# Routing weights copied by ScalarE and multiplied on GpSimd, a second input buffer, and a new order of all engines in a two-layer cross-attention and mixture-of-experts kernel

**Profile.** How to read it: one execution, slowest core, us unless ns; L and a number is a source line. 1 busy time by engine, 2 the same in 40 slices (tenths; PEclk the granted TensorE clock), 3 DMA queues, 4 the chain that set the end, 5 groups by cost and what they waited for, 6 DMA issues and landing times.

```text
span 272.4 us, 5602 instructions
## 1 busy us (share of the span) xinstructions
PE 251.5 (92%) x2053; PEld 172.1 (63%) x2053; DVE 198.7 (73%) x529; ACT 172.0 (63%) x323; POOL 78.0 (29%) x94
## 2 busy tenths in 40 slices
PE   8999999898999899979998999889999998899894
PEld 6645666534776577536785776456865776577584
DVE  2539678966676899986768899975878988714473
ACT  1666752684966748887757768878657581573530
POOL 8049812105356021108632211055450220001000
PEclk9999999977999999999999999999999999999999
DMA  5500165250000490260003800630005314300001
GB/s 142 241 0 0 49 188 86 109 124 0 2 4 0 129 193 2 113 136 24 2 1 116 192 13 2 196 74 2 4 35 149 51 60 122 89 4 2 0 0 39
DMA packets 15258, 18.36 MB, mean 67 GB/s; under 512 B 1152, under 2 KB 9344, under 8 KB 15232
## 3 DMA queue, kind: packets, MB, share of 16 engines
q1 hardware_dynamic: 15232, 18.02, 25.0%
HBM read 10.67 MB, written 7.34 MB: 66 GB/s over the span
## 4 chain that ended last, share of the span: by engine, by line
PE 54%; issue 15%; DVE 14%; ACT 10%; POOL 3%; DMA 2%; SPq 0%; POOLq 0%; ACTq 0%
PE psA L1413 5%; PE psD L1593 4%; PE psO L1689 4%; PE psA L1369 3%; PE psA L1423 3%; PE psO L1435 2%; DVE E L967 2%; PE psD L1352 2%; PE psC L1640 2%; ACT lnx L551 2%; ACT Qm L577 2%; PE psA L1357 2%; DMA ctx<-in_ctx 2%; DVE hrec L964 2%; PE psA L1448 2%
## 5 line engine op out<-in xcount | busy, mean ns | idle before, releaser
L483 POOL TENSOR_TENSOR hs<-E 128x512 f32<-128x512 f32 x16 | 21.9, 1367 | 61.3 <-ACT E L593 61.3
L1352 PE MATMUL psD<-onesr 128*128 128x512 f32 x97 | 31.8, 452 | 1.0 <-POOL onesr L443 1.0
L956 DVE TENSOR_REDUCE negM<-psA 128x128 fp32r<-128x1024 f32 x14 | 17.1, 1224 | 16.4 <-PE psA L1413 14.7
L463 POOL TENSOR_TENSOR lnrs<-lnve,nhalf 128x2 f32<-128x2 f32 x16 | 11.7, 733 | 55.0 <-DVE lnve L922 55.0
L704 ACT ACTIVATE E<-psC 128x1024 f32<-128x1024 f32 x16 | 16.5, 1028 | 15.1 <-PE psC L1577 14.9
L1352 PEld LDWEIGHTS psD<-onesr 128*128 128x128 f32 x97 | 18.7, 207 | 6.8 <-issue 2.9
L1689 PE MATMUL psO<-pack,hid 128*128 128x128 f32 x160 | 21.3, 277 | 0.0
L1689 PEld LDWEIGHTS psO<-pack,hid 128*128 128x128 f32 x160 | 20.0, 191 | 1.5 <-DVE hid L1138 0.7
L967 DVE TENSOR_TENSOR E<-E,hrec 128x1024 f32<-128x1024 f32 x16 | 19.8, 1240 | 0.5
L1413 PE MATMUL psA<-Qm,Kg 64*128 64x512 f32 x56 | 16.3, 660 | 3.2 <-ACT Kg L571 2.2
L1036 DVE TENSOR_REDUCE negM<-psC 128x8 f32<-128x1024 f32 x14 | 17.0, 1218 | 2.8 <-PE psC L1539 2.8
(11 more groups left out here) (232 smaller groups left out, 637.7 us busy)
## 6 DMA issues: line engine op xcount, KB each, us to landing
KS<-k_stack SPq DMA_DIRECT2D x8, 384.0 KB, 5.9
QS<-q_stack SPq DMA_DIRECT2D x12, 192.0 KB
k_stack<-Kh SPq DMA_DIRECT2D x8, 256.0 KB, 2.9
q_stack<-Qh SPq DMA_DIRECT2D x6, 256.0 KB, 2.3
xin<-in_x SPq DMA_DIRECT2D x4, 256.0 KB, 4.5
ctx<-in_ctx SPq DMA_DIRECT2D x4, 256.0 KB, 4.2
k_stack<-Kl SPq DMA_DIRECT2D x4, 256.0 KB, 2.2
out<-y SPq DMA_DIRECT2D x4, 256.0 KB, 4.2
```

Source lines behind the costliest of these rows:

```text
L483: p.tensor_tensor(hs[:, 0:4], e[:, 0:4], e[:, 4:8], ALU.add).then_inc(hs_step, 1)
L956: v.tensor_reduce(negM0[:], scores0(g, b)[:, :].rearrange("p (h q) -> p q h", h=H0), AX.X, ALU.max, negate=True).then_inc(m0_ready, 1)
L1352: t.matmul(ps, onesr[:], onesr[:].unsqueeze(1).to_broadcast([128, 4, 128]), start=True, stop=True)
```

**Starting point.**

| | before |
|---|---|
| time, median of 3 (lowest to highest) | 274.12 us (273.18 to 275.82) |
| the profiled execution's own time | 274.32 us |
| span of the profiled execution | 272.4 us |
| TensorE matmul busy | 251.5 us (92%) |
| TensorE weight load busy | 172.1 us (63%) |
| VectorE busy | 198.7 us (73%) |
| ScalarE busy | 172.0 us (63%) |
| GpSimd busy | 78.0 us (29%) |
| mean granted TensorE clock | 0.987 of full speed |

**Reference program.**

```python
x = x + attn0(layernorm(x), ctx)    # 8 heads of 16; softmax over the HEADS (axis 1), not over the keys
x = x + ffn0(layernorm(x))          # both sides rounded to int8 steps by absmax, one 128x128 product
x = x + attn1(layernorm(x), ctx)    # 16 heads of 8, key mask, softmax over the keys, biases
# the last step: 8 experts (64 wide), top 6 of 8 by softmax of a router, and a shared expert (128 wide)
scores = softmax(x @ router_w)
topk_w, topk_idx = top_k(scores, 6)
f_all = einsum('tef,efd->ted', silu(x @ w_gate) * (x @ w_up), w_down)
y = sum(take_along_axis(f_all, topk_idx) * topk_w) + silu(x @ ws_gate) * (x @ ws_up) @ ws_down
x = x + y
```

**Change tried.** The product with the routing weights leaves VectorE. ScalarE first copies each block of weights from PSUM into one of two new SBUF tiles `wc`, and GpSimd multiplies `sg` by it into `hid`; TensorE's down product waits for a new semaphore `weighed`. The input has two buffers, so the load of group g + 1 is issued a group earlier, and the steps of the first layer norm and of the first transposes of group g + 1 stand at the end of the stage before. The lists of all five queues are in another order, and the numbers of `spin` matmuls differ; the `both` stage has none any more. The diff is cut: the lists of `stage_a`, part of those of `both` and `stage_c`, and the declarations are left out.

```diff
         @block.sync
         def _(sp):
             def load_x(g):
-                if g > 0:
+                if g > 1:
                     for h in range(2):
-                        sp.wait_ge(full[f"A{h}"], upto(g - 1, f"O0p{h}"))
-                sp.dma_start(xin[:], x_d[bass.ts(g, GB)].rearrange("b t d -> t b d")).then_inc(s_x, 16)
+                        sp.wait_ge(full[f"A{h}"], upto(g - 2, f"O0p{h}"))
+                sp.dma_start(xin[g % 2][:], x_d[bass.ts(g, GB)].rearrange("b t d -> t b d")).then_inc(s_x[g % 2], 16)
 
             def load_ctx(g):
                 if g > 0:
...
+                if i == 0:
+                    wait(pool, ln[0]["out"], g)
+                    wait(pool, ln[0]["out2"], min(g, 1))
...
+            def c2_weigh(m, i):
+
+                n, bU, use = NB * m + i, bank_of(m, f"U{i}"), f"W{i - 1}"
+                pool.wait_ge(drained[bank_of(m, use)], upto(m, use))
+                pool.wait_ge(drained[bU], upto(m, f"U{i}"))
+                if i >= 2:
+                    pool.wait_ge(down_done, n - 1)
+                elif m > 0:
+                    pool.wait_ge(down_done, n - 2)
+                p.tensor_tensor(hid[i % 2][:], sg[i % 2][:], wc[i % 2][:], ALU.mult).then_inc(weighed, 1)
...
+            def both(g):
+                m = g - 1
+                if has_next(g):
+                    rstd(0, g + 1)
+                fills(g)
+                headsum(g, 1)
+                headsum(g, 2)
+                rstd(3, m)
                 headsum(g, 3)
                 rstd_half(1, g, 0)
-
-            def both(g):
-                m = g - 1
-                rstd_half(1, m, 1)
-                rstd_half(2, m, 0)
-                rstd_half(2, m, 1)
-                rstd(0, g)
-                headsum(g, 0)
-                bias_residual(m)
-                headsum(g, 1)
-                headsum(g, 2)
-                fills(g)
-                headsum(g, 3)
+                rstd_half(1, g, 1)
+                rstd_half(2, g, 0)
+                c2_weigh(m, 1)
+                c2_weigh(m, 2)
+                rstd_half(2, g, 1)
+                c2_weigh(m, 3)
+                c2_weigh(m, 4)
+                bias_residual(g)
+                if has_next(g):
+                    headsum(g + 1, 0)
...
             def normalize(i, src, g):
                 act.wait_ge(ln[i]["shift"], g + 1)
+                if i == 0:
+                    wait(act, full["A0"], prev(g, "lnT0"))
                 for b in range(GB if i == 0 and g > 0 else GB // 2):
                     ins = a.activation(lnx[i][:, b], src[:, b], ACT.Identity, bias=lnnm[i][:, b:b + 1],
                                        scale=lnrs[i][:, b:b + 1])
                 ins.then_inc(ln[i]["out"], 1)
 
             def a1_ln(g):
-                act.wait_ge(s_x, 16 * g + 16)
-                normalize(0, xin, g)
+                act.wait_ge(s_x[g % 2], 16 * (g // 2) + 16)
+                normalize(0, xin[g % 2], g)
 
...
+            def c2_wcopy(m, i):
+
+                use = f"W{i - 1}"
+                wfull(use, m)
+                wait(act, weighed, NC * m + i - 2)
+                bW = bank_of(m, use)
+                a.copy(wc[i % 2][:], bank[bW]).then_inc(drained[bW], 1)
+
             def c2_silu(m, i):
                 wfull(f"G{i}", m)
 
-                if i >= 2:
-                    last = "U0" if i == 2 else f"W{i - 3}"
-                    act.wait_ge(drained[bank_of(m, last)], upto(m, last))
+                if i == 0:
+                    wait(act, weighed, NC * m)
+                elif i == 2:
+                    act.wait_ge(drained[bank_of(m, "U0")], upto(m, "U0"))
+                elif i > 2:
+                    act.wait_ge(weighed, NC * m + i - 2)
                 bG = bank_of(m, f"G{i}")
                 a.activation(sg[i % 2][:], bank[bG], ACT.Silu).then_inc(drained[bG], 1)
...
+                c2_exp(m)
+                normalize_half(1, x1, g, 0)
+                a3_v1(g)
+                a3_o0(g, 1)
+                warm_silu()
+                c2_silu(m, 0)
+                a3_qT(g, 0)
+                c2_silu(m, 1)
+                a3_x1(g, 1)
+                c2_silu(m, 2)
+                c2_w(m)
+                normalize_half(1, x1, g, 1)
+                a3_km(g)
+                c2_wcopy(m, 1)
+                normalize_half(2, x2, g, 0)
+                a3_qT(g, 1)
+                c2_wcopy(m, 2)
+                a3_t2(g, 0)
+                c2_silu(m, 3)
+                c2_wcopy(m, 3)
+                a3_q1(g, 0)
+                if has_next(g):
+                    a1_diag(g + 1)
+                c2_silu(m, 4)
+                a3_q1_low(g, 0)
+                normalize_half(2, x2, g, 1)
+                c2_wcopy(m, 4)
+                a3_t2(g, 1)
+                if has_next(g):
+                    a1_ln(g + 1)
+                a3_q1(g, 1)
+                a3_q1_low(g, 1)
+                if has_next(g):
+                    a1_t(g + 1)
+                warm_exp()
+                if has_next(g):
+                    a1_tc(g + 1)
...
-            def c2_weigh(m, i):
-
-                n, bU = NB * m + i, bank_of(m, f"U{i}")
-                wfull(f"W{i - 1}", m)
-                dve.wait_ge(drained[bU], upto(m, f"U{i}"))
-                if i >= 2:
-                    dve.wait_ge(down_done, n - 1)
-                bW = bank_of(m, f"W{i - 1}")
-                v.tensor_tensor(hid[i % 2][:], sg[i % 2][:], bank[bW], ALU.mult).then_inc(drained[bW], 1)
...
                 b_max(m, 6)
+                b_max(m, 7)
                 a2_max(g, 0)
-                b_max(m, 7)
-                a3_sums(m)
                 b_mx(m)
                 a2_max(g, 1)
+                if has_next(g):
+                    a1_stats(g + 1)
                 a2_norm(g, 0)
                 a2_max(g, 2)
+                c2_rec(m, 0)
                 a2_norm(g, 1)
-                a2_max(g, 3)
-                c2_rec(m, 0)
-                a2_norm(g, 2)
                 c2_rec(m, 1)
                 c2_stats(m, 0)
+                a2_max(g, 3)
+                if has_next(g):
+                    normalize(0, xin[(g + 1) % 2], g + 1)
                 c2_stats(m, 1)
+                normalize(3, x3, m)
+                a2_norm(g, 2)
+                c2_t(m)
                 a3_stats1(g, 0)
-                normalize(3, x3, m)
                 a2_norm(g, 3)
-                c2_t(m)
+                c2_soft(m)
                 normalize_half(1, x1, g, 0)
+                c2_topk(m)
                 a3_quant(g, 0)
-                c2_soft(m)
-                c2_topk(m)
-                a3_x2(g, 0)
                 c2_keep(m)
                 a3_stats1(g, 1)
                 c2_hidden(m, 0)
+                a3_x2(g, 0)
+                normalize_half(1, x1, g, 1)
                 a3_stats2(g, 0)
-                normalize_half(1, x1, g, 1)
                 c2_w(m)
                 a3_quant(g, 1)
+                normalize_half(2, x2, g, 0)
                 c2_hidden(m, 1)
-                normalize_half(2, x2, g, 0)
-                c2_weigh(m, 1)
+                c2_hidden(m, 2)
                 a3_x2(g, 1)
-                c2_hidden(m, 2)
                 a3_stats2(g, 1)
-                c2_weigh(m, 2)
                 c2_hidden(m, 3)
                 normalize_half(2, x2, g, 1)
-                c2_weigh(m, 3)
-                if has_next(g):
-                    a1_stats(g + 1)
                 c2_hidden(m, 4)
-                c2_weigh(m, 4)
-                if has_next(g):
-                    normalize(0, xin, g + 1)
                 b_max(g, 0)
+                a3_sums(g)
                 b_max(g, 1)
                 c2_out(m)
...
-                    wdrained(f"W{i - 1}", m)
+                    pe.wait_ge(weighed, NC * m + i)
...
             def both(g):
                 m = g - 1
+                a3_q1_split(m, 1)
                 b_scores(m, 2)
                 a1_t(g)
                 b_scores(m, 3)
                 a1_tc(g)
+                b_scores(m, 4)
                 a1_q(g)
-                b_scores(m, 4)
+                b_scores(m, 5)
                 a1_k(g)
-                b_scores(m, 5)
                 b_scores(m, 6)
+                b_scores(m, 7)
                 a2_scores(g, 0)
                 a1_v(g)
-                b_scores(m, 7)
+                b_turn(m)
                 a2_bias(g, 0)
-                b_turn(m)
-                a2_scores(g, 1)
                 c1_scores(m, 0)
                 c1_scores(m, 1)
-                a2_bias(g, 1)
+                a2_scores(g, 1)
                 c1_scores(m, 2)
                 c1_scores(m, 3)
                 c1_av(m, 0)
-                a2_scores(g, 2)
                 c1_scores(m, 4)
                 c1_scores(m, 5)
-                a2_av(g, 0)
-                a2_bias(g, 2)
+                a2_bias(g, 1)
                 c1_av(m, 1)
                 c1_scores(m, 6)
-                a2_scores(g, 3)
                 c1_scores(m, 7)
```

(133 more changed lines are left out.)

237 lines of the change are left out of this document (87 added, 150 removed).

**Estimate beforehand.** TensorE sets the time, its matmuls filling 251.5 of 272.4 us; 4.5 us (stage starts) + 1.2 (stage middles) - 0.8 (last weighing) = 4.9 us less, 269.2 us, with 8 chances in 10 between 264.5 and 275.0 us.

**Effect.** The kernel now needs 4.6% more time.

The changed kernel takes 286.67 us, the median of four runs (284.51 to 289.71), against 274.39 us for the kernel before, which was run once more beside it. The ratio is 1.0458, with a 95% interval of 1.0379 to 1.0537: it is slower by 4.6%, 12.3 us between the medians. The profiled execution took 284.51 us and its span is 282.7 us, 10.3 us more than before. The runs of one kernel spread more than usual here, because the mean granted clock differs from run to run (0.963 to 0.974 after); the ratios leave disturbed runs out.

What follows compares the result with a forecast made beforehand.

Steps and rivals of the forecast that it cites:

- The starts of the middle stages: Start of each `both` stage: earlier layer norm and transposes cut TensorE's idle time, 1.5 us back at three starts, 4.5 us.
- The middle of the stages: Middle of a stage, 1.11 us idle (140 to 153 us): with spins dropped, 0.4 us back three times, 1.2 us.
- The ends: First start, at a clock of 0.86, left as it is; last stage loses only the weighing's 0.8 us.
- The weighing: VectorE's 0.683 us becomes about 1.37 us on GpSimd: off TensorE's path in `both` stages, 0.8 us lost in the last.
- The way to the other side that I named: Two GpSimd weighings delay the second half's layer-norm root; TensorE waits 2 us in three stages, starts gain nothing: 278.9 us.

**Why the prediction was wrong.**

I forecast 269.2 us, a gain of 4.9 us, and gave 0.14 to a kernel slower by over 1%. It took 286.67 us, 12.3 us more than before.

**The main cause is the new order of the engines' lists at the two ends.** Of the 10.3 us by which the profiled span grew, 4.0 us lie in the start and 4.0 us in the last stage's attention part; the three middle stages together are only 1.5 us longer, the last stage's experts 0.8 us. With nothing but the lists of before put back at the two ends (the first steps of the program, and the attention part of the last stage) the ratio to the kernel before falls from 1.046 to 1.024: about 6 of the 12 us. A second pair of kernels that differ in these lists alone took 285.05 and 279.98 us. Moving the multiplication back to VectorE in the new lists gave nothing back.

At the start TensorE now wants the transposes of the layer norm first, whose input is ready at 8.7 us, and idles 2.52 us for them. The context, transposed at 6.8 us in the kernel before, comes behind. ScalarE loads its table (1.28 us) only when the layer norm's statistics are there, at 6.5 us, not at 0.7 us. Then the clock is at 0.50. The first attention scores come at 17.5 us, not at 14.2 us. With 13 more filler matmuls at the start the clock stayed at 1.00 and they still came at 16.4 us, so here most of the loss is waiting. In the last stage it is mostly the clock: TensorE idles 1.1 us more than before up to the router's input, the clock goes to 0.50, and the router's input comes 4.0 us later. In the changed kernel with nothing but the load of the stacked keys issued earlier, TensorE idled no longer than before in this part, the mean clock was 0.79, and the part took 5.7 us more than in the kernel before.

**The other half has no cause that an experiment shows.** With the ends put back, the span is still 6.3 us longer: 1.9 us in the start, 2.1 us in the middle stages, 2.3 us in the last stage (1.5 us in its attention part, at a mean clock of 0.94, and the weighing's 0.8 us). In each middle stage the trace shows two waits of TensorE that the kernel before has not: 1.16 us for an exponential in the PSUM tile that it wants to write, and 1.10 us for a normalization that GpSimd's addition holds up, 6.8 us in three stages. Every kernel that kept these middle lists has both, whether GpSimd or VectorE weighed. They are not a net loss of 6.8 us: against them stand the gain at the starts of the stages, the dropped filler, and a first middle stage that is 1.7 us shorter, since its clock no longer falls (0.84 on the mean over its first 21 us before).

The move and the lists can't be priced apart. The move alone, in the lists of before, gave a ratio of 1.038, nearly the 1.046 of the whole change. The new middle lists and ScalarE's copies with VectorE multiplying, the ends put back, gave 1.035. Each alone loses over 3%, and together, with the new ends, they lose 4.6%, so the parts don't add up.

**The starts of the middle stages: right, too large.** I counted 1.5 us back at each start from the earlier layer norm and transposes. In the second middle stage the idle time in 17 us fell from 2.45 to 1.45 us; in all three 0.9 to 1.2 us came back.

**The middle of the stages: a step that failed.** I counted 0.4 us back three times because the spins are dropped. The opposite came: with two dependent steps drawn together, 20 us in the middle of a stage hold 2.57 us of idle time in place of 1.18 us, 1.4 us more. The sum had a term only for what the change was seen to remove, and no term for the waits that new neighbours in a list make.

**The ends: the step that failed most, a term put at nothing without a reason.** I gave the start no term and the last stage only the weighing's 0.8 us, though their lists were reordered too. They cost 4.0 us and 4.0 us more. At the ends the lists hold the steps of one group only, so no second group's steps stand between two that depend on each other.

**The weighing: right in the last stage, not quite in the middle.** 0.8 us lost in the last stage was forecast, 16.28 us became 17.05 us, 0.77 us; I took 1.37 us for GpSimd's multiplication and it took 1.28 us. I put it off TensorE's path in the middle stages. With GpSimd multiplying only a quarter of the columns (0.46 us each time) the experts' part of a middle stage took 23.6 us in place of 24.4 us, so GpSimd's work there costs 0.8 us that I had at nothing. VectorE is no better place for it in the new lists: with VectorE multiplying from the same copies, and the ends put back in both, the kernel was no faster (ratio 1.035, against 1.024 with GpSimd). In the lists of before the move by itself costs more: TensorE waits 3.8 us for the weighed block, and the ratio is 1.038. A part I did not see is that GpSimd's 1.28 us also hold VectorE up, which made an addition of 0.42 us last 1.25 us.

**The way to the other side that I named** had a time of 278.9 us (without the last stage's 0.8 us, which belongs in that sum too) and the wrong place: the second half's layer-norm root does stand behind two weighings, but it waited for VectorE's input and began at once when that came. The root that mattered was another one, placed ahead of an addition so that the addition ran during the normalization.

What stays open: the two middle waits were never undone alone; the new middle lists and ScalarE's copies were not separated; and why the clock falls in the last stage is not shown. More filler did not keep it up, and with the attention lists of before and the same busy time it still fell to 0.65, where the kernel before kept 1.00. One kernel with the attention lists of before, and VectorE's weighing from PSUM, even took 31.8 us for this part (28.5 to 29.6 us in the other three, 26.9 us before).

**What to carry to other kernels.**

A reordering of long in-order lists costs or gains by itself, whatever change it comes with. Go through it list by list, and for each pair of steps that become neighbours ask what the second one waits for, first in the stages at the ends, where no second group's steps fill a gap. When an operation goes from VectorE to GpSimd, look at which VectorE operations will run beside it, and put those that set the critical path where GpSimd is quiet; copies into SBUF pay when they free a PSUM bank that the next product wants.

**What the runs showed of the hardware.**

- Some VectorE instructions whose inputs are all in SBUF wait out a GpSimd multiplication: an addition of 0.42 us lasted 1.25 us, a normalization of 0.34 us lasted 1.30 us, and a scalar_tensor_tensor on 128x2 elements, 0.15 us alone, lasted 1.28 us. The multiplication with one operand in PSUM kept its 0.68 us, and so did normalizations beside a GpSimd root on 128x2 elements (0.60 us for two, in the kernel before).
- In the last stage the clock fell to 0.50 although no single wait there was longer than 1.1 us (2.42 us busy of 3.72), and more filler matmuls at the stage's start did not prevent it. A clock that fell cost more than the idle time before it: about 3 us against 1.1 us.
- The same kernel gets different clocks: 0.963 to 0.974 in the four runs after, over 5 us of time. The last stage up to the router's input differs by 2 us (31.0 to 33.1 us) between kernels whose engines have the same lists there, and the experts' part of a middle stage took 24.4 us at full clock and 25.5 or 25.6 us at a mean clock of 0.96 or 0.97, so a gain of 1 to 2 us elsewhere can't be read from the total.
- ScalarE's first table load came at 0.73 us in the kernel before, whose first step is a copy that waits for TensorE, and at 6.50 us after, where the first step is an activation that waits for VectorE. With the start's lists of before put back it was at 0.73 us again. Why it stands ahead of the wait in one and behind it in the other is open.
